# The last stage as a software pipeline over eight chunks

### What does this kernel compute?

```python
def _layernorm(x, axis=-1, eps=1e-05):
    m = jnp.mean(x, axis=axis, keepdims=True)
    v = jnp.var(x, axis=axis, keepdims=True)
    return (x - m) / jnp.sqrt(v + eps)
...
        # _L1_attn_ref, end; res is its input h
        out = res + _lin(out, Wf, bf)
        res2 = out
        on = _ln(out, g2, b2)
        ffn = _lin(jax.nn.relu(_lin(on, Wr1, br1)), Wr2, br2)
        return res2 + ffn
...
        # _L1_ffn_ref
        x_prev = jnp.concatenate([jnp.zeros((B, 1, C), x.dtype), x[:, :-1, :]], axis=1)
        xr = mu_r * x + (1.0 - mu_r) * x_prev
        xk = mu_k * x + (1.0 - mu_k) * x_prev
        r = jax.nn.sigmoid(jnp.einsum('btc,dc->btd', xr, W_r))
        k = jnp.einsum('btc,dc->btd', xk, W_k)
        k_act = jnp.square(jax.nn.relu(k))
        out = r * jnp.einsum('btc,dc->btd', k_act, W_v)
...
    h = _layernorm(x, axis=-1) * (1 + ca) + sa
    x = x + ga * _L1_attn_ref(h, ...)
    h = _layernorm(x, axis=-1) * (1 + cb) + sb
    x = x + gb * _L1_ffn_ref(h, L1_ffn_W_r, L1_ffn_W_k, L1_ffn_W_v, L1_ffn_mu_r, L1_ffn_mu_k)
```

### What was edited?

The loop over batches is replaced by straight code over 11 iterations. In iteration `it`, chunk `it` does A and B, chunk `it - 1` C, D and E, chunk `it - 2` G, and chunk `it - 3` R, K and V, in one fixed order on each engine. Four chunks are so in work at once. Buffers are per chunk: two for `h` and `r`, four for `x`, three for `tmp`, and the time mixing has operands of its own. The transposes A read the attended rows where they lie, with no copy ahead. The rows of the first normalisation are now written by GpSimd, those of the second by ScalarE, both by VectorE before. The sigmoid is done per chunk. The semaphores start at zero and the block that raised them first is gone.

The diff, cut. The lines that it takes out of the engines' programs are left out, they stand in the kernel above.

```diff
+    ALL = BATCH * CHUNKS
+    X_SLOTS, TMP = 4, 3
+    DEPTH = 3
+
+
     uses = []
...
+    for it in range(ALL + DEPTH):
+        for kind, back, first, end in (("A", 0, 0, KT), ("C", 1, 0, KT), ("R", 3, 0, PAIRS), ("K", 3, 0, KT),
+                                       ("B", 0, 0, PAIRS), ("D", 1, 0, HT // 2), ("G", 2, 0, KT),
+                                       ("D", 1, HT // 2, HT), ("V", 3, 0, PAIRS), ("E", 1, 0, PAIRS)):
+            if 0 <= it - back < ALL:
+                uses += [(kind, it - back, n) for n in range(first, end)]
+    PER = {"A": KT, "B": PAIRS, "C": KT, "D": HT, "E": PAIRS, "G": KT, "R": PAIRS, "K": KT, "V": PAIRS}
     with ExitStack() as ctx:
         room = Room(nc, ctx, "tl")
...
-        att = sb("att", [P, TILES, DIM])
-        h, x, r, hat = (sb(n, [P, TILES, DIM]) for n in ("h", "x", "r", "hat"))
-        a_t = room.pair("a_t", [P, KT, SEQ])
-        b_t = room.pair("b_t", [P, KT, SEQ])
-        f = room.pair("f", [P, F_SLOTS, CHUNK])
-        tmp = sb("tmp", [P, 2, CHUNK])
+        h, r = sb("h", [P, 2, CT, DIM]), sb("r", [P, 2, CT, DIM])
+        x = sb("x", [P, X_SLOTS, CT, DIM])
+        hat1, hat2 = sb("hat1", [P, CT, DIM]), sb("hat2", [P, CT, DIM])
+        a_t, b_t = room.pair("a_t", [P, KT, CHUNK]), room.pair("b_t", [P, KT, CHUNK])
+        a_rows, b_rows = room.pair("a_rows", [P, KT, CHUNK]), room.pair("b_rows", [P, KT, CHUNK])
+        f, k2 = room.pair("f", [P, HT, CHUNK]), room.pair("k2", [P, KT, CHUNK])
...
-        start_counters(nc, room)
...
-                load_first(0)
...
-                trip_of(BATCH - 1, True)
-                sp.wait_ge(out_stored, at(BATCH, 16, 0))
+                load_h(1)
+                load_gate(0, 0)
+                load_x(0)
+                load_x(1)
+                load_gate(0, 1)
+                for n in range(2):
+                    load_gate(1, n)
+                for c in range(2, X_SLOTS):
+                    load_x(c)
+                for it in range(ALL + DEPTH):
+                    if it + 2 < ALL:
+                        sp.wait_ge(r_ready, PAIRS * (it + 1))
+                        load_h(it + 2)
+                    done = it - DEPTH
+                    if done >= 0:
+                        sp.wait_ge(out_ready, PAIRS * (done + 1))
+                        sp.dma_start(tokens(out_d)[done], x[:, done % X_SLOTS]).then_inc(out_stored[done % X_SLOTS], 16)
...
+                        if done + X_SLOTS < ALL:
+                            sp.wait_ge(out_stored[done % X_SLOTS], 16 * (done // X_SLOTS + 1))
+                            load_x(done + X_SLOTS)
...
+                def hat_rows(c):
+                    pool.wait_ge(rstd1_ready, c + 1)
+                    wait_last(pool, "C", c - 1)
+                    for t in range(CT):
+                        pool.tensor_scalar(hat1[:, t], r[:, c % 2, t], moments[:, 0, t, 0:1], rstd[:, 0, t:t + 1],
+                                           ALU.subtract, ALU.mult).then_inc(hat1_ready, 1)
...
+                def middle(c):
+                    pool.wait_ge(x_biased, c + 1)
+                    for n in range(PAIRS):
+                        part = y[:, n]
+                        pool.wait_ge(y_ready, PAIRS * c + n + 1)
+                        pool.tensor_tensor(part, part, over_tiles(gates[:, c // CHUNKS % 2, 0], 2),
+                                           ALU.mult).then_inc(pool_step, step.one())
+                        step.wait()
+                        place = x[:, c % X_SLOTS, pair_of(n)]
+                        pool.tensor_tensor(place, place, part, ALU.add).then_inc(x1_ready, 1)
+
+                step.wait()
                 bias_h(0)
...
+                for it in range(ALL + DEPTH):
+                    c0, c1, c2, c3 = groups(it)
+                    if c2 is not None:
+                        root(1, c2)
+                    if c0 is not None:
+                        bias_x(c0)
+                        if c0 + 1 < ALL:
+                            bias_h(c0 + 1)
+                        root(0, c0)
+                        hat_rows(c0)
+                    if c3 is not None:
+                        result(c3)
+                    if c1 is not None:
+                        middle(c1)
 
...
+                for it in range(ALL + DEPTH):
+                    c0, c1, c2, c3 = groups(it)
+                    if c0 is not None:
                         for k in range(KT):
+                            turn("A", c0, k, attended[:, c0 * CT:(c0 + 1) * CT])
+                    if c1 is not None:
+                        pe.wait_ge(hat1_ready, CT * (c1 + 1))
+                        for k in range(KT):
+                            turn("C", c1, k, hat1)
+                    if c3 is not None:
+                        pe.wait_ge(rows_ready, 2 * KT * c3 + KT)
+                        for n in range(PAIRS):
+                            to_tokens("R", c3, n, a_rows, w_r, KT)
+                        pe.wait_ge(rows_ready, 2 * KT * (c3 + 1))
                         for m in range(KT):
+                            to_features("K", c3, m, w_k, b_rows)
+                    if c0 is not None:
+                        pe.wait_ge(a_ready, KT * (c0 + 1))
+                        for n in range(PAIRS):
+                            to_tokens("B", c0, n, a_t, w_f, KT)
+                    if c1 is not None:
+                        pe.wait_ge(b_ready, KT * (c1 + 1))
+                        for m in range(HT // 2):
+                            to_features("D", c1, m, w_r1, b_t)
+                    if c2 is not None:
+                        pe.wait_ge(hat2_ready, CT * (c2 + 1))
+                        for k in range(KT):
+                            turn("G", c2, k, hat2)
+                    if c1 is not None:
+                        for m in range(HT // 2, HT):
+                            to_features("D", c1, m, w_r1, b_t)
+                    if c3 is not None:
+                        pe.wait_ge(k_ready, KT * (c3 + 1))
+                        for n in range(PAIRS):
+                            to_tokens("V", c3, n, k2, w_v, KT)
+                    if c1 is not None:
+                        pe.wait_ge(f_ready, HT * (c1 + 1))
+                        for n in range(PAIRS):
+                            to_tokens("E", c1, n, f, w_r2, HT)
...
+                def hat_rows(c):
+                    act.wait_ge(shift2_ready, c + 1)
+                    wait_last(act, "G", c - 1)
+                    for t in range(CT):
+                        act.activation(hat2[:, t], x[:, c % X_SLOTS, t], ACT.Identity, bias=shift2[:, t:t + 1],
+                                       scale=rstd[:, 1, t:t + 1]).then_inc(hat2_ready, 1)
...
+                for it in range(ALL + DEPTH):
+                    c0, c1, c2, c3 = groups(it)
+                    if c0 is not None:
+                        a_high(c0)
+                    if c1 is not None:
+                        normed(c1)
+                    if c3 is not None:
+                        receptance(c3)
+                        keys(c3)
+                    if c2 is not None:
+                        hat_rows(c2)
+                    if c1 is not None:
+                        for m in range(HT // 2):
+                            expanded(c1, m)
+                    if c2 is not None:
+                        turned(c2)
+                    if c1 is not None:
+                        for m in range(HT // 2, HT):
+                            expanded(c1, m)
+                    if c2 is not None:
+                        token_before(c2, 0)
+                        for i in range(1, 2 * KT):
+                            token_before(c2, i)
+                            rows_high(c2, i - 1)
+                        rows_high(c2, 2 * KT - 1)
 
...
+                def statistics2(c):
+                    vec.wait_ge(hat2_ready, CT * c)
+                    statistics(1, x[:, c % X_SLOTS], lambda n: vec.wait_ge(x1_ready, PAIRS * c + n + 1))
+
+                def deviation1(c):
+                    vec.wait_ge(root_ready[0], c + 1)
+                    newton_rsqrt(vec, step, rstd[:, 0], var[:, 0], scratch[:, 0])
+                    step.wait()
+                    vec.tensor_copy(scratch[:, 0], rstd[:, 0]).then_inc(rstd1_ready, 1)
+
+                def deviation2(c):
+                    vec.wait_ge(root_ready[1], c + 1)
+                    newton_rsqrt(vec, step, rstd[:, 1], var[:, 1], scratch[:, 1])
+                    step.wait()
+                    vec.scalar_tensor_tensor(shift2[:], moments[:, 1, :, 0], -1.0, rstd[:, 1], ALU.mult,
+                                             ALU.mult).then_inc(shift2_ready, 1)
+
...
+                for it in range(ALL + DEPTH):
+                    c0, c1, c2, c3 = groups(it)
+                    if c0 is not None:
+                        a_low(c0)
+                    if c1 is not None:
+                        b_low(c1)
+                    if c2 is not None:
```

(149 more changed lines are left out.)

407 lines of the change are left out of this document (147 added, 260 removed).

### What did one profiled run look like?

One profiled execution on the slowest core, in us unless ns is written; L12 is line 12 of the kernel. 1 busy time (PEld: TensorE's weight loads), 2 busy tenths in 40 slices (PEclk: granted clock), 3 DMA queues, 4 the chain that ended last, 5 costly groups with the idle time before them and its releaser, 6 DMA issues. The chain is left out here.

```text
span 3454.9 us, 55074 instructions
## 1 busy us (share of the span) xinstructions
PE 3093.5 (90%) x18240; PEld 2538.9 (73%) x18240; DVE 2292.2 (66%) x4937; ACT 1317.6 (38%) x1835; POOL 862.0 (25%) x851
## 2 busy tenths in 40 slices
PE   3998876999999999978699999999999999976666
PEld 2777754787787778757388888888888888866665
DVE  4776637687768767757566666666666666636776
ACT  1444424332233233235344444444444444424444
POOL 0111110000000000011134444444444444453343
PEclk7999987999999999987799999999999999987888
DMA  3000015233223322334300000000000000010111
GB/s 117 19 31 25 25 34 169 78 95 106 87 79 107 93 81 92 107 118 147 87 19 18 18 18 18 18 18 18 18 18 18 18 18 18 12 54 11 52 52 40
DMA packets 152866, 187.61 MB, mean 54 GB/s; under 512 B 33044, under 2 KB 96148, under 8 KB 152220
## 3 DMA queue, kind: packets, MB, share of 16 engines
q1 hardware_dynamic: 152012, 185.53, 17.8%
q10 hardware_dynamic: 720, 0.40, 0.0%
HBM read 148.72 MB, written 32.93 MB: 53 GB/s over the span
## 5 line engine op out<-in xcount | busy, mean ns | idle before, releaser
L1982 PEld LDWEIGHTS at_out<-at_values,at_prob 128*128 128x128 f32 x8192 | 999.0, 191 | 75.1 <-issue 2.1
L1982 PE MATMUL at_out<-at_values,at_prob 128*128 (+1 forms) x8192 | 1013.6, 275 | 0.0
L2049 DVE TENSOR_REDUCE at_half_max<-at_max 128x1 f32<-128x512 f32 x1024 | 659.3, 686 | 408.0 <-PE at_max L1947 402.0
L2024 ACT ACTIVATE at_prob<-at_score 128x1024 f32<-128x1024 f32 x512 | 524.9, 1025 | 723.9 <-PE at_score L1957 722.1
L1135 ACT ACTIVATE moe_hidden<-moe_hidden,moe_b 128x512 f32<-128x512 f32 x320 | 220.5, 691 | 652.9 <-PE moe_hidden L125 595.4
L1947 PE MATMUL at_max<-at_k_stack,at_q_stack 96*128 96x512 bf16 x1024 | 326.2, 388 | 32.0 <-DMA at_k_stack<-parts_dram 20.2
L1957 PE MATMUL at_score<-at_q_stack,at_k_stack 120*128 120x512 bf16 x1024 | 307.8, 381 | 0.4 <-ACT at_prob L2024 0.4
L1913 POOL TENSOR_TENSOR at_product<-at_mixed,at_weight 128x1024 f32<-128x1024 f32 x64 | 123.0, 1922 | 714.0 <-DVE at_weight L2105 714.0
L123 PE MATMUL moe_hidden<-moe_x_t_hi,moe_w_hi 128*128 128x512 f32 x640 | 256.8, 401 | 22.8 <-PEq L932 18.4
L123 PE MATMUL moe_y<-moe_scaled_hi,moe_w_hi 128*128 128x512 f32 x640 | 255.4, 399 | 0.0
L125 PE MATMUL moe_hidden<-moe_x_t_hi,moe_w_lo 128*128 128x512 f32 x640 | 253.9, 397 | 0.0
(11 more groups left out here) (372 smaller groups left out, 5124.0 us busy)
## 6 DMA issues: line engine op xcount, KB each, us to landing
moe_spread<-expert_weights_dram SPq DMA_DIRECT2D x512, 128.0 KB, 2.9
parts_dram<-pj_parts SPq DMA_DIRECT2D x16, 768.0 KB, 3.5
at_q_stack<-parts_dram SPq DMA_DIRECT2D x384, 32.0 KB, 1.7
at_k_stack<-parts_dram SPq DMA_DIRECT2D x384, 32.0 KB, 1.7
moe_x<-x_ga_dram SPq DMA_DIRECT2D x16, 512.0 KB, 4.7
moe_load_staging<-in_moe_w_dram SPq DMA_DIRECT2D x16, 512.0 KB, 4.9
ga_x_ln<-in_x_dram SPq DMA_DIRECT2D x4, 1024.0 KB, 5.7
ga_x_res<-in_x_dram SPq DMA_DIRECT2D x4, 1024.0 KB, 5.6
```

Of the source, the lines that this page charges most:

```text
L1982: mm = pe.matmul(bank[:, place:place + V_USED], prob[head.half][:, j, t * P:(t + 1) * P], values[:, b * TILES + j, 0:V_USED], start=(j == ...
L2024: act.activation(prob[scoring.half][:, t], score_ps[t % 2][:], ACT.Exp).then_inc(prob_ready, 1)
L2049: vec.tensor_reduce(half_max[:, t, half:half + 1], max_ps[half][:], X_AXIS, ALU.max).then_inc(max_read, 1)
```

### What were the times without the change?

| what | us |
|---|---|
| median time of three runs | 3458.68 |
| time of the profiled execution | 3456.74 |
| its span | 3454.9 |
| TensorE busy | 3093.5 (90%) |
| VectorE busy | 2292.2 (66%) |
| ScalarE busy | 1317.6 (38%) |
| GpSimd busy | 862.0 (25%) |
| last attention matmuls, start and length | 3057.26, 16.24 |
| first matmul of the last stage | 3095.71 |
| first loading of the sigmoid table in batches 1, 2 and 3 (L2486) | 3175.62, 3263.08, 3349.08 |

### Did it help?

New time over old: 0.9879, so faster.

The changed kernel takes 3415.53 us, the median of four runs (3412.33 to 3420.98); the kernel before took 3457.86 us beside it. The ratio is 0.9879, with a 95% interval of 0.9865 to 0.9894: 42.3 us less, where 71 were forecast. It lies inside the range of 3358 to 3417 us by only 1.5 us, and the longest of the four runs, 3420.98 us, lies above it.

A forecast was written before the change was run, and what follows sets the result against it. No engine but the chain inside a batch was taken to bound the last stage; 12 us to the first matmul, 8 x 33 = 264 and about 35 for filling and draining gave 311 against 381, so 3387 us (3358 to 3417).

The forecast's parts named there:

- The stage was a chain with idle engines: Last stage, 381 us: no engine bounds it, the chain inside a batch does; other chunks' matmuls fill TensorE's waits.
- Filling and draining: Last stage: three partly used steps, put at about 35 us in the sum of 311 us.
- The full step: Last stage, per chunk: VectorE about 28 us, step taken as 33 us against 43.6 before, eight steps 264 us.
- The first wait: Start of the last stage: 12 us to the first matmul, with the copy that held it for 22.2 us dropped.
- The moved rows as a gain: Normalising rows, 22.1 us, go from VectorE to GpSimd and ScalarE, taking 2.8 us per chunk off VectorE.
- The way to the other side: Last stage: in-order waits across four chunks stretch a step to 44 us, ending at 3475 us; slower by over 0.2%: 0.04.

### Why was the prediction right, and where its sum was off?

**The stage was a chain with idle engines, and filling them pays: right.** In the old order no engine was busy for more than 65% of the 381 us of the last stage, and TensorE waited 81.0 us for the rows of the normalisations. Four chunks in work at once brought the stage to 338.0 us and the kernel from 3457.86 to 3415.53 us (ratio 0.9879). The batches kept one after the other, but written out in straight code and with the attended rows read in place, took 3445.82 us. So some 30 of the 42.3 us come with the overlapped order, and that is the main cause of the gain. The other 11 to 12 come with the straight code and the dropped copy. I had priced only the shorter start of these.

**The forecast of 3387 us was too low, and the range held narrowly.** The gain was 42.3 us and not 71, and 3415.53 us is 1.5 us inside the upper end of 3417. The direction and its reason were right; that the number fell inside the range was in part luck. The sum had 12 us for the start, eight steps of 33 and 35 us for filling and draining, 311 us in all; the stage took 338.0.

**Filling and draining: the term that missed most.** After 13.9 us of first wait the stage took 324.1 us: 57.5 to the first transpose of the second normalised rows, seven distances of 33.1 in the mean (232.0), and 34.6 from the last of these to the end. Eight steps of that mean are 265 us, as in the sum, and 59 are left where it had 35. So of the 27 us that the sum missed 24 are here, 2 in the first wait and 1 in the steps. The sum counted three partly used steps. Eleven iterations for eight chunks that each pass through four of them have five with all four groups of work and six with fewer, and at the end these are hardly shorter: 31.1 and 29.7 us with one or two chunks missing.

**The full step: too short by 2.6 us, which the mean hides.** I took VectorE's old busy time, subtracted the rows that leave it and got 28 us for a chunk, with 33 us for a step. (The sum has 87.2 us for a batch where its two starts are 87.46 apart, which changes this by 0.1 us.) The measured full step is 35.3 to 35.9 us and VectorE is busy for 32 of them. Its busy time over the stage stayed at 243.6 us (244.7 before), though 22.1 us of rows had left. A busy time is not a property of the operations alone: it holds what another engine makes them wait. In the new order GpSimd gates the result while VectorE mixes tokens. The same mixing operation went from 750 to 1074 ns in the mean and the low part behind it from 690 to 1641 ns, 26.3 us together. This is the part that subtracting could not see. A second collision was already in the old busy time and went over with it: GpSimd adds the biases (in the old order it also gates) while VectorE does the Newton step, the refinement of one over the deviation, and an operation of it on 4 columns takes 2.29 us beside an add of 2.33 us. The Newton steps took 37.6 us in the old order and 35.1 in the new one.

The page "SBUF — State Buffer" of the Trainium skill says, in "Who interferes with whom", that a VectorE instruction with two SBUF inputs and a GpSimd instruction that reads SBUF exclude each other for a whole instruction. For GpSimd's gating and adding the trace agrees in the operations named, and VectorE's product with its one input in PSUM, tl_sig, kept its 0.68 us. For GpSimd's rows, an operation with one input and two columns of scalars that reads SBUF as well, VectorE is not held: 14 of its two-input subtractions that ran beside them took 0.70 us in the mean, as without. GpSimd pays there instead, with 5.04 us for four rows beside two of these subtractions and 6.88 beside the mixing, where they take 4.84 with VectorE nearly idle. Here the page and the measurement differ, and the measurement decides.

**What the stretches cost is shown by taking them away.** A single added wait, which lets GpSimd add the biases only after the Newton step and takes no work away, brought the kernel to 3392.47 us: 23.1 us less, with the Newton steps at 10.5 us in all, VectorE busy 216.7 us and the steps at 31.3 to 31.8 us. Cutting the gating of the result to 2 columns, with the Newton step still stretched, gave 3381.86 us; cutting the adds of the biases, with the mixing still stretched, gave 3384.70 us. In each of these two a full step lost 4 to 5 us and VectorE 4 to 5 us of busy time. The changed kernel shows it too: in the one full step with a single add of a bias VectorE was busy for 29.8 us and the step took 32.5.

**That VectorE's load and not the chain of data sets a full step is mostly shown.** The rival was the chain from the feed-forward part through the second normalisation to its transposes. A whole iteration of slack in it shortened a step by only about 1 us, to 34.3 and 34.7 (3418.06 us in all), and shortening the mixing, which that chain reaches only through VectorE's queue, shortened a step by 4.5 us. But VectorE is idle for 3.1 to 4.3 us of a full step, and with the first rows back on VectorE a step was 1 us shorter though VectorE was a little busier. So the step is VectorE's work with the waits inside its queue, and below about 31 us something else holds it: with the added wait VectorE was busy for 27.9 us of one step and 26.2 of the next, and that was 31.8 us long against 31.3.

**The first wait: about right.** I put 12 us between the last attention matmul and the first of the last stage; it is 13.9, against 22.2 before. The copy did not hold the first matmul for all of the 22.2: without it 13.9 are left.

**The moved rows as a gain: wrong.** GpSimd needs 1328 ns for what VectorE does in 409. With the first normalisation's rows put back on VectorE the kernel took 3409.59 us, no slower and perhaps 6 us faster (the intervals overlap), while VectorE's mixing stayed long. These rows are neither the gain nor the cause of the stretch.

**The way to the other side**, in-order waits across four chunks that stretch a step to 44 us, did not come. The steps did wait across chunks, at 35.6 us.

### What carries over to other kernels?

When a pipeline puts two engines side by side that took turns before, don't carry over their busy times. List which operations of VectorE read two operands from SBUF, and see what GpSimd will be doing in the same microseconds. Then look at the trace for the same operation at two lengths: an operation on a few columns that takes as long as the neighbour's big one was held by it. Do this for the old order as well: a stretch that was there before is in the busy time that you start from. A wait that makes GpSimd's off-path work start a little later can be worth more than the work that was moved to it, here 23 us for one line. And when you add up a software pipeline, count the iterations in which some stage is missing: here they are six of eleven, and what came on top of eight steps was 59 us.

### What did the runs show of the hardware that was not expected?

- Operations of VectorE on 128x4 take 0.17 us alone and 2.2 to 2.3 us beside a GpSimd add of 128x1024 (2.33 us): in proportion the smallest operations are hit hardest.
- The collision depends on the kind of GpSimd's operation. Beside its tensor_scalar on the rows (from 3189.11 to 3194.12 us in the changed kernel) VectorE's subtraction with both inputs in SBUF, tl_f_lo, started at 3189.70 and at 3191.10 us and took 0.69 us each time, as ever, and so did 14 such operations, at 0.70 us in the mean. Nor did GpSimd's root on 128x4, a two-input operation of 1.39 us at 3221.91, lengthen the two tl_f_lo that began at 3221.74 (1.28 us together). Where VectorE mixed beside these rows, in the kernel with the added wait, GpSimd was the one that became slower: its four rows took 6.88 us there, against 4.84 with VectorE nearly idle in the first iteration, and the mixing took 0.79 us in the mean in place of 0.75.
- That tensor_scalar costs GpSimd 1.22 us for 256 columns at its fastest, while a tensor_tensor on 512 columns takes 1.28 us.
- In the loop ScalarE loaded a table (1.28 us) twice per batch for the same functions for which the straight code loads one once.
